# Attention steps in twos: another order of score, maximum, projection and values matmuls on TensorE

## The edit

Within each pair but the last, double steps stand in twos. The even one runs: values products of the double step before, unit, scores, unit, scores, unit, projection. The odd one runs: projection, scores, unit, scores, values products, row sums. Even double steps so have three units and odd ones one. ScalarE's and VectorE's orders follow. Two units move from pair 0 to the prologue (batch 0) or beside the MLP of the batch before (batch 1), some values projections move by one double step, and the first load of the exponential's table moves into the prologue.

```diff
-            ("v", 2), ("max", 1, 2), ("v", 3)]
+            ("max", 1, 2), ("v", 2), ("max", 1, 3), ("v", 3), ("max", 1, 4)]
+PROLOGUE_BANKS = {("v", 3): (4,), ("max", 1, 4): (0, 1)}
...
-BESIDE_W1[9] = ("v", 0)
-BESIDE_W2 = NEXT_UNITS[:8]
-AFTER_W2 = NEXT_UNITS[8:11]
+BESIDE_W1.update({9: ("v", 0), 12: NEXT_UNITS[0], 14: NEXT_UNITS[1]})
+BESIDE_W2 = NEXT_UNITS[2:10]
+AFTER_W2 = NEXT_UNITS[10:]
...
 def units_at(p, d):
-    own = [(p, u) for u in OWN_UNITS]
-    if p == 0:
-        own = [(p, u) for u in NEXT_UNITS[11:]] + own
-    units = own + ([(p + 1, u) for u in NEXT_UNITS] if p < PAIRS - 1 else [])
-    extra = len(own) - len(OWN_UNITS)
-    first, last = 2 * d + min(d, extra), 2 * d + 2 + min(d + 1, extra)
-    return units[first:first + 1], units[first + 1:last]
+    if p == PAIRS - 1:
+        return [(p, u) for u in OWN_UNITS][2 * d:2 * d + 2]
+    units = [(p, u) for u in OWN_UNITS] + [(p + 1, u) for u in NEXT_UNITS]
+    return units[2 * d:2 * d + 3] if d % 2 == 0 else units[2 * d + 1:2 * d + 2]
...
-    if d in (3, 4) and p < PAIRS - 2:
-        return [(p + 2 - p % 2, ("v", 2 * (p % 2) + d - 3))]
+    if d in (4, 5) and p < PAIRS - 2:
+        return [(p + 2 - p % 2, ("v", 2 * (p % 2) + d - 4))]
...
-    if d == 2 and p > 0:
+    if d == (2 if p == PAIRS - 1 else 1) and p > 0:
         return p - 1, 1
...
+def ring_items(p, d):
+    units, products = units_at(p, d), products_beside(p, d)
+    return products + units if p < PAIRS - 1 and d % 2 else units + products
...
 # ScalarE
-            act.wait_ge(consts, 1)
+                if item == ("proj", 2):
+                    act.wait_ge(consts, 1)
+                    a.activation(small[:, 16:17], nhalf[:, 0:1], ACT.Exp)
...
+                        products = [(to, to % 2, item, RING[b, to, item][0]) for to, item in products_beside(p, d)]
+                        late = last or d % 2 == 0
+                        if not late:
+                            for one in products:
+                                projection(b, *one)
...
+                        for n in range(2):
+                            exponential(b, p, 2 * d + n)
+                            if d < 7 or not last:
+                                fill(S + n)
+                        if late:
+                            for one in products:
+                                projection(b, *one)
+                        if not last and sums_beside(p, d):
+                            take_sums(b, *sums_beside(p, d))
+                        if 0 < p < PAIRS - 1 and d == 7:
                             attention_lead(b, p - 1, slice(0, T))
...
 # TensorE
-                    for d in range(STEP2):
-                        max_units(units_at(p, d)[0])
...
-                        scores(b, p, par, 2 * d)
-                        scores(b, p, par, 2 * d + 1)
-                        max_units(units_at(p, d)[1])
-                        for to, item in products_beside(p, d):
-                            projection(b, to, item, RING[b, to, item][0])
...
+                        elif d % 2 == 0:
+                            values_behind(d)
+                            maxima(*units[0])
+                            scores(b, p, par, 2 * d)
+                            maxima(*units[1])
+                            scores(b, p, par, 2 * d + 1)
+                            maxima(*units[2])
+                            products(d)
+                        else:
+                            products(d)
+                            scores(b, p, par, 2 * d)
+                            maxima(*units[0])
+                            scores(b, p, par, 2 * d + 1)
+                            values_behind(d)
+                            sums(d)
```

More of the change, by code:

```diff
@@ L53 @@
 STAT_STEPS = (4, 6)
-LEAD_STEP = 6
 VECTOR_ADDS = (6, 7) + tuple(range(TT + 1, STEPS))
@@ L154, in ring_uses @@
         for item in NEXT if b else PROLOGUE:
-            take_item(b, None, item, RING_NEXT if b else RING_FIRST)
+            if b == 0 and item in PROLOGUE_BANKS:
+                for bank in PROLOGUE_BANKS[item]:
+                    take((b, None, item), (bank,))
+            else:
+                take_item(b, None, item, RING_NEXT if b else RING_FIRST)
         taken = []
@@ L158, in ring_uses @@
             for d in range(STEP2):
-                for units in units_at(p, d):
-                    for to, item in units:
-                        take_item(b, to, item, RING_MAIN)
-                for to, item in products_beside(p, d):
+                for to, item in ring_items(p, d):
                     take_item(b, to, item, RING_MAIN)
@@ L866, in beside_item, with norm_rest @@
                     projection(b, 0, 0, item, RING[b, None, item][0])
-            def norm_rest(b, h, ks=range(KD)):
-                for k in ks:
+            def norm_rest(b, h):
+                for k in range(KD):
                     dve.wait_ge(lnT_done, (ln_seq(b, 0) * 2 + h) * 2 + k + 1)
@@ L949, in _ @@
                 else:
-                    norm_rest(0, 0, [0])
+                    norm_rest(0, 0)
                 scale_rows(0, 0, h, xs)
-            norm_rest(0, 0, [1])
             norm_rest(0, 1)
@@ L995, in pair @@
                     for d in range(STEP2):
-                        for units in units_at(p, d):
-                            for to, item in units:
+                        if last and d == 1:
+                            take_output(b, p - 1, 1)
+                        if not last and d == 2 and p > 0:
+                            over_sums(b, p - 1, 1, 0)
+                        if not last and d == 6:
+                            over_sums(b, p, 0, 0)
+                        for to, item in ring_items(p, d):
+                            if item[0] == "max":
                                 maxima(b, to, item, RING[b, to, item])
+                            else:
+                                projection(b, to, to % 2, item, RING[b, to, item][0])
                         if last:
-                            if d == 1:
-                                take_output(b, p - 1, 1)
                             if d == 2:
@@ L1024, in pair @@
                             continue
[L1025 to L1032, removed]
+                        if d == 3 and p > 0:
+                            over_sums(b, p - 1, 1, 1)
+                        if d == 7:
+                            over_sums(b, p, 0, 1)
+                            if p == PAIRS - 2:
+                                normalise(b, p, 0)
                 for_pairs(pair)
@@ L1288, in pair @@
                         S = g * STEPS + 2 * d + 2
[L1289 to L1300, removed]
+                        for n in range(2):
[8 more added lines that the diff above has]
+                        if 0 < p < PAIRS - 1 and d == 7:
                             attention_lead(b, p - 1, slice(0, T))
-                a.activation(small[:, 16 + b:17 + b], nhalf[:, 0:1], ACT.Exp)
+                if b > 0:
+                    a.activation(small[:, 16 + b:17 + b], nhalf[:, 0:1], ACT.Exp)
                 for_pairs(pair)
@@ L1562, in pair, with values_behind @@
                     last = p == PAIRS - 1
-                    def max_units(units):
-                        for to, item in units:
-                            maxima(b, to, par if to == p else 1 - par, item, RING[b, to, item])
-                    for d in range(STEP2):
-                        max_units(units_at(p, d)[0])
-                        if b == 0 and p == 0 and d == 1:
-                            pe.wait_ge(mod_step, 6)
-                        scores(b, p, par, 2 * d)
-                        scores(b, p, par, 2 * d + 1)
-                        max_units(units_at(p, d)[1])
-                        for to, item in products_beside(p, d):
-                            projection(b, to, item, RING[b, to, item][0])
+                    def values_behind(d):
                         if d > 0:
@@ L1583, in pair, with products, sums @@
                             pv(b, p - 1, STEPS - 1)
-                        wanted = sums_beside(p, d)
-                        if wanted:
-                            row_sums(b, *wanted)
+                    def products(d):
+                        for to, item in products_beside(p, d):
+                            projection(b, to, item, RING[b, to, item][0])
+                    def sums(d):
+                        if sums_beside(p, d):
+                            row_sums(b, *sums_beside(p, d))
+                    for d in range(STEP2):
+                        units = [(b, to, par if to == p else 1 - par, item, RING[b, to, item]) for to, item in units_at(p, d)]
+                        if b == 0 and p == 0 and d == 1:
+                            pe.wait_ge(mod_step, 6)
+                        if last:
+                            for unit in units[:1]:
+                                maxima(*unit)
+                            scores(b, p, par, 2 * d)
```

(12 more changed lines are left out.)

## The computation

```python
qkv = x @ W_qkv                      # x: layer norm, scaled and shifted by the condition
q, k, v = jnp.split(qkv, 3, axis=-1) # each reshaped to (B, T, 16, 64)
attn = jnp.einsum('bqhd,bkhd->bhqk', q, k) * 64 ** (-0.5)
attn = jax.nn.softmax(attn, axis=-1)
out = jnp.einsum('bhqk,bkhd->bqhd', attn, v).reshape(Bq, Tq, INNER)
return out @ W_out + b_out
```

## The kernel as it stood

| | |
|---|---|
| median of three runs | 1085.57 us (1083.02 to 1087.29) |
| the profiled execution's own time | 1083.97 us |
| its span | 1082.0 us, 17480 instructions |
| PE busy | 1049.1 us (97%), 6572 matmuls |
| DVE, ACT, POOL busy | 725.1, 730.7, 662.0 us (67%, 68%, 61%) |
| granted TensorE clock | 0.998 |
| 80 to 440 us (attention of batch 0) | PE busy 354.84 of 360 us |
| 580 to 940 us (attention of batch 1) | PE busy 355.58 of 360 us |

### Profiler output for the unedited kernel

The page is one execution under the profiler, slowest core; times in us unless marked ns, Lnnn a source line. Parts: engine busy times, 40 slices in busy tenths (PEclk is TensorE's granted clock), DMA queues, the critical chain, the costliest instruction groups (busy, mean ns, idle before and its releaser), DMA issues.

```text
span 1082.0 us, 17480 instructions
## 1 busy us (share of the span) xinstructions
PE 1049.1 (97%) x6572; PEld 681.8 (63%) x6572; DVE 725.1 (67%) x1167; ACT 730.7 (68%) x862; POOL 662.0 (61%) x365
## 2 busy tenths in 40 slices
PE   7899999999999998999999999999999999899997
PEld 6665555565556553888786556555555555458986
DVE  5656566666666677975886556665757667677677
ACT  3357777877777788383255777777777777855434
POOL 2079798978888996101003888988878797821000
PEclk9999999999999999999999999999999999999999
DMA  5100200011000001201003020000000100020101
GB/s 171 40 30 27 63 30 31 20 35 55 21 30 31 30 21 59 88 2 49 20 1 108 30 69 30 30 21 30 30 30 20 31 27 33 20 84 5 41 1 39
DMA packets 29951, 41.52 MB, mean 38 GB/s; under 512 B 4102, under 2 KB 22956, under 8 KB 29868
## 3 DMA queue, kind: packets, MB, share of 16 engines
q1 hardware_dynamic: 29836, 40.39, 11.3%
q10 hardware_dynamic: 32, 0.01, 0.0%
HBM read 38.16 MB, written 2.23 MB: 37 GB/s over the span
## 4 chain that ended last, share of the span: by engine, by line
PE 86%; DVE 6%; ACT 4%; issue 2%; POOL 1%; DMA 0%; ACTq 0%; DVEq 0%; POOLq 0%
PE ps L1486 20%; PE ps L1446 18%; PE ps L1465 15%; PE ps L1417 9%; PE ps L1499 8%; PE ps L1425 5%; PE ps L1623 4%; PE ps L1475 2%; DVE mpart L848 2%; PE ps L1512 1%; ACT pb L1271 1%; PE ps L1664 1%; PE ps L1396 1%; ACT xT L1185 1%; PE ps L1705 1%
## 5 line engine op out<-in xcount | busy, mean ns | idle before, releaser
L697 POOL TENSOR_TENSOR acc<-acc,pb 128x1024 f32<-128x1024 f32 x176 | 421.2, 2393 | 66.8 <-ACT pb L1271 50.6
L848 DVE TENSOR_REDUCE mpart<-ps 128x1 f32<-128x512 f32 x512 | 328.5, 684 | 189.3 <-PE ps L1446 188.0
L1271 ACT ACTIVATE pb<-ps 128x1024 f32<-128x1024 f32 x256 | 261.8, 1023 | 132.1 <-PE ps L1465 130.5
L1232 ACT COPY ps<-mb 128x1024 f32<-128x1024 f32 x256 | 260.2, 1017 | 23.8 <-DVE xs L790 1.3
L1486 PE MATMUL ps<-pb,vn 128*64 128x512 f32 x1024 | 247.5, 605 | 5.1 <-DVE o_raw L823 4.5
L1446 PE MATMUL ps<-pt 64*128 64x512 f32 x1536 | 234.2, 409 | 6.1 <-DVE mpart L848 4.7
L1446 PEld LDWEIGHTS ps<-pt 64*128 64x128 f32 x1536 | 135.0, 185 | 123.5 <-issue 96.6
L1465 PE MATMUL ps<-pt 64*128 64x512 f32 x1536 | 202.5, 394 | 5.9 <-ACT ps L1232 5.9
L1465 PEld LDWEIGHTS ps<-pt 64*128 64x128 f32 x1536 | 144.6, 185 | 50.1 <-ACT ps L1232 16.9
L547 POOL TENSOR_TENSOR rstd<-veps,nhalf 128x4 f32<-128x4 f32 x16 | 17.2, 1076 | 202.4 <-DVE veps L772 202.4
L1486 PEld LDWEIGHTS ps<-pb,vn 128*64 128x64 f32 x1024 | 62.6, 136 | 119.2 <-issue 79.6
(11 more groups left out here) (173 smaller groups left out, 1525.2 us busy)
## 6 DMA issues: line engine op xcount, KB each, us to landing
mb<-negative_rows SPq DMA_DIRECT2D x32, 512.0 KB, 3.7
wraw<-in_L_cond_W_qkv_dram SPq DMA_DIRECT2D x32, 128.0 KB, 2.4
wvraw<-in_L_cond_W_qkv_dram SPq DMA_DIRECT2D x16, 128.0 KB, 3.7
negative_rows<-negT SPq DMA_DIRECT2D x128, 1.0 KB
Wof<-in_L_cond_W_out_dram SPq DMA_DIRECT2D x2, 1024.0 KB, 6.3
W1s<-in_L_cond_W_dram SPq DMA_DIRECT2D x2, 1024.0 KB, 5.0
W2s<-in_L_cond_W_dram SPq DMA_DIRECT2D x2, 1024.0 KB, 7.7
xs<-in_x_dram SPq DMA_DIRECT2D x4, 256.0 KB, 4.8
```

Source lines behind the costliest of these rows:

```text
L697: g_.tensor_tensor(acc[:, c, :, :], other, pb[:, s % 4, :, :], ALU.add).then_inc(presum_done, 1)
L848: v.tensor_reduce(mpart[:, h * TPC + t, kc:kc + 1], ring[bank], AX.X, ALU.max).then_inc(ring_free[bank], 1)
L1232: a.copy(st[S % 2], mb[:, S // TT % NC, :, :]).then_inc(fill_done, 1)
L1271: a.activation(pb[:, s % 4, :, :], st[s % 2], ACT.Exp, scale=DH ** -0.5).then_inc(exp_done, 1)
```

## Expected

TensorE was taken to bound the kernel in both batches' attention loops. From 1085.57 us, less 14 for saved turns and 3 at the start, plus 37 to 49 of waits, came 1106 to 1118, taken as 1110 us, range 1078 to 1121.

## On the chip

Run time went up by 2.8%.

| | before | after |
|---|---|---|
| median | 1085.68 us (4 runs) | 1115.26 us (1114.83 to 1116.45, 4 runs) |
| ratio to before | | 1.0277, 95% interval 1.0255 to 1.0299 |
| the profiled execution's own time, its span | 1083.97, 1082.0 us | 1114.83, 1112.9 us |
| PE busy | 1049.1 us | 1065.7 us |
| granted TensorE clock | 0.998 | 1.0 |

The change made the kernel 29.6 us slower. The traces say where: from the first scores of a batch to the first matmul of its output projection, batch 0 went from 387.83 to 400.74 us and batch 1 from 386.68 to 400.46, 26.7 of the 30.9 us between the spans of the two profiled executions, although each loop had two units fewer to do. The stretch between the loops grew by 2.1 us, the one ahead of them by 2.2, each with two units more in it; the end stayed the same.

What follows compares the result with a forecast made beforehand.

Steps and rivals of the forecast that it cites:

- The first step: In both batches' attention loops TensorE's matmuls stand end to end, so what its order adds or removes moves the end.
- the wait that was forecast: In even double steps, units 0.685 us of scores apart wait for ring banks: 0.33 to 0.44 us per spacing, 37 to 49 us.
- the upper end: Wait in even double steps with units 1.81 us apart, as in pair 0: 0.44 us per spacing, 49 us.
- The lower end: Wait in even double steps with units 1.7 us apart, a unit not restarting behind a wait: 0.33 us per spacing, 37 us.
- The edges: At the start, the earlier table load and two units moved out of pair 0 give back some 3 us of waits.
- The turns of TensorE: In the attention loops, two turns saved per two double steps, about 0.1 us each: 11 to 17 us over 56 twos.
- The case for faster: Reductions free the banks in time behind 0.685 us of scores, leaving saved turns and start: about 1069 us, chance 0.17.

## Looking back

### Why the prediction came out right

The forecast was 1110 us, 1078 to 1121, slower; 1115.26 us was measured. The direction and the cause were forecast as they came. Two of its three sizes were too small, one that adds time and one that saves it; they partly cancelled, and that the time came this near is in part luck.

The first step was that TensorE bounds the attention loops, so that each wait there is added to the end. It held: of the 30.9 us between the two profiled executions the loops grew by 26.7, and the stretch behind them by nothing.

The main cause is the wait that was forecast. In every second double step (a double step is two attention steps, each with six score matmuls) a unit of maxima (six matmuls whose two banks VectorE reduces) now stands only six score matmuls behind another, and needs one of the two banks that the other filled, out of a ring of three. From unit to unit 1.81 us pass for 1.37 us of work. With VectorE's reductions cut to a quarter of their columns, and nothing else changed, the changed kernel fell from 1115.26 to 1075.1 us, while the kernel before with the same cut fell by only 3, to 1082.78. With three quarters of the columns the spacing fell from 1.81 to 1.68 us, as much as the reduction itself became shorter (0.13 us), and the ratio to before from 1.0277 to 1.0159. This is shown, both by taking the wait away and by its dose.

The size of the wait was forecast at 37 to 49 us: two spacings of 0.33 to 0.44 us in each of 56 double steps, taken at about 41. Counted from starts, such a step takes 4.53 us from its first unit to the projection behind it, where the same groups without a wait take 3.63 (an estimate from their times elsewhere in these traces: 0.80 behind values products, 0.685 in a row, 0.77 ahead of a projection). That is 0.90 us for its two spacings, about 50 us in all, the upper end. The lower end assumed a unit that does not restart behind a wait; but the first unit stands behind values products and holds TensorE 0.80 us, the second restarts behind a wait and holds it 0.77, and the third 0.89 ahead of a projection. The count also left spacings out: where no projection stands between a pair of double steps, the odd step's unit is six scores behind the even step's last one too. There are 16 of these, also 1.81 us apart, another 7 us. So the wait was about 57 us by this estimate. Reductions of a quarter took 40 us off and not 57; part of the rest is that these 16 spacings stayed at 1.79 us, as their scores then waited for ScalarE to fill their banks.

The edges (two units moved out of the first pair of heads, the exponential's table loaded earlier) were forecast to give 3 us. Alone on the kernel before they gave 2.5 us (ratio 0.9977, 0.9967 to 0.9986).

The turns of TensorE from one kind of matmul to another were forecast to be 112 fewer and to save 11 to 17 us. In the traces the two attention loops hold 332 turns before and 224 after, 108 fewer. The price was too low, as it was read from the units alone, about 0.1 us a turn, and the matmuls on the other side of a turn pay as well. Eight values products held TensorE for 1.87 us with a turn at both ends, 1.77 with only the one ahead and 1.82 with only the one behind; six projection matmuls 1.59 us with both, 1.49 and 1.46 with one. For the same matmuls, projections, values products and row sums took 17 us less in the two loops, waits left out, and score and unit groups stand at 32 fewer turns of about 0.1 us, which is 3 us more: about 20 us, an estimate from starts. The Trainium skill, TensorEngine Tiling (Array Packing), section Key Properties, says that changing the tiling mode drains TensorE. The traces agree that a turn costs time on both of its sides.

So 57 us of wait in place of 41 and 20 us of saving in place of 14 partly cancel, and the time came out 5 us above the point. With the edges these sizes add up to some 34 us against the 29.6 measured; the rest was not traced.

The case for faster (reductions in time behind 0.685 us of scores, about 1069 us) failed on the reduction's length: with reductions of 0.28 us the same order did run in 1075.1.

### What to carry to other kernels

When an order is changed to save turns of TensorE, list for each buffer of a ring who frees it and how long that takes, and lay it beside the work that now stands between two users: here 0.19 us to the reduction's start, 0.69 us of reduction and 0.15 us back to TensorE make 1.03 us, against 0.685 us of scores. Count such pairs over the borders of the steps too, and price a turn on both of its sides. Measure such a wait from start to start and not by recorded idle time, and test it by changing the reader's length, not the order: two reorderings meant as tests brought in new waits of their own.

### What the runs showed that was not expected

- The idle column understated the wait: 18.9 us were put down to the reductions, while the 128 spacings, 0.44 us too long each, make 56. A group of six score matmuls is shown as 0.85 us and the next can start after 0.685, so the first 0.17 us of a wait count as busy; PE busy rose by 16.6 us with the same matmuls.
- Two projections back to back can't be followed at once by a unit in a ring of three banks: ScalarE's copies and VectorE's subtractions (0.59 and 0.69 us each) then hold the banks, and with the four units of two double steps spread two and two this cost up to 1.31 us of idle time in an odd step, and the kernel took 1135.51 us. The change's own placing puts six scores between the projections and the unit, and that kernel took 1115.26 us.
- ScalarE's timing follows the place of the scores: with the even step's two groups of scores together and one of its two tight spacings moved to the odd step, waits for its fills rose from 5.8 to 25.9 us, and the kernel took 1126.78 us.
